# Four small jobs of a pipelined transformer block take other places in their iteration, and ScalarE's first work changes order

**Trace summary.** One profiled execution on the slowest core, in us unless ns is written; L12 is line 12 of the kernel. 1 busy time (PEld: TensorE's weight loads), 2 busy tenths in 40 slices (PEclk: granted clock), 3 DMA queues, 4 the chain that ended last, 5 costly groups with the idle time before them and its releaser, 6 DMA issues.

```text
span 1047.9 us, 25247 instructions
## 1 busy us (share of the span) xinstructions
PE 942.3 (90%) x8128; PEld 694.0 (66%) x8128; DVE 776.8 (74%) x2232; ACT 690.0 (66%) x1680; POOL 569.8 (54%) x1033
## 2 busy tenths in 40 slices
PE   7878999999899989999999998988889899999897
PEld 6755666666666656666666666655456889998575
DVE  3468898998888878988888988976534357964464
ACT  2327777777767767767776776766566577776663
POOL 1535555677757767666766667764356144555000
PEclk9969999999999989999999999998899999999999
DMA  3233333333333223333233333332143133321721
GB/s 90 69 110 85 93 105 101 88 92 108 109 92 94 86 84 105 115 96 92 84 104 101 111 90 87 94 85 87 39 139 97 41 95 100 85 75 54 201 81 41
DMA packets 103753, 97.01 MB, mean 93 GB/s; under 512 B 11205, under 2 KB 95447, under 8 KB 99015
## 3 DMA queue, kind: packets, MB, share of 16 engines
q1 hardware_dynamic: 92535, 82.69, 28.1%
q0 software_dynamic: 4576, 9.42, 2.7%
q10 hardware_dynamic: 6512, 3.29, 1.3%
HBM read 67.78 MB, written 26.71 MB: 90 GB/s over the span
## 4 chain that ended last, share of the span: by engine, by line
PE 60%; DVE 15%; DMA 8%; issue 5%; ACT 5%; SPq 3%; POOL 3%; ACTq 1%; DVEq 0%; POOLq 0%
PE bank L678 10%; PE bank L656 7%; DVE arena L1272 6%; PE bank L645 6%; PE bank L813 5%; PE bank L888 5%; PE bank L802 5%; PE bank L633 5%; PE bank L878 4%; DMA big<-split_qk 2%; PE bank L739 2%; DMA arena<-sorted_tokens 2%; PE bank L694 2%; DMA big<-max_parts 2%; PE bank L726 1%
## 5 line engine op out<-in xcount | busy, mean ns | idle before, releaser
L1272 DVE TENSOR_REDUCE arena<-bank 128x2 f32<-128x512 f32 x512 | 349.0, 684 | 101.5 <-PE bank L656 97.5
L957 ACT ACTIVATE arena<-bank 128x512 f32<-128x512 f32 x512 | 303.2, 602 | 147.0 <-PE bank L645 146.7
L656 PE MATMUL bank<-big 72*128 72x256 bf16 x1024 | 203.4, 282 | 19.2 <-DMA big<-split_qk 11.1
L645 PE MATMUL bank<-big 75*128 75x256 bf16 x1024 | 198.8, 276 | 3.2 <-issue 1.6
L656 PEld LDWEIGHTS bank<-big 72*128 72x128 bf16 x1024 | 87.0, 101 | 98.5 <-issue 33.5
L678 PE MATMUL bank<-arena 128*32 128x256 f32 x2048 | 141.5, 395 | 0.5 <-ACT arena L957 0.5
L1702 POOL DMA_INDIRECT moe_out<-arena x71 | 70.4, 991 | 86.3 <-DVE arena L1450 84.4
L645 PEld LDWEIGHTS bank<-big 75*128 75x128 bf16 x1024 | 98.8, 98 | 23.6 <-issue 6.1
L1087 ACT ACTIVATE arena<-bank,arena 128x128 f32<-128x128 f32 x284 | 81.0, 369 | 33.8 <-PE bank L878 33.8
L678 PEld LDWEIGHTS bank<-arena 128*32 128x32 f32 x2048 | 54.8, 112 | 50.0 <-issue 26.0
L633 PE MATMUL bank<-ident,arena 128*128 128x128 f32 x448 | 79.4, 284 | 5.5 <-DVE arena L1358 1.3
(11 more groups left out here) (198 smaller groups left out, 1847.7 us busy)
## 6 DMA issues: line engine op xcount, KB each, us to landing
big<-split_qk SPq DMA_DIRECT2D x192, 192.0 KB
split_qk<-arena SPq DMA_DIRECT2D x64, 192.0 KB, 2.3
arena<-sorted_tokens SPq DMA_DIRECT2D x71, 64.5 KB, 1.9
res<-in_x SPq DMA_DIRECT2D x32, 128.0 KB, 4.3
arena<-mod_rows SPq DMA_DIRECT2D x64, 64.0 KB, 2.9
arena<-mod_rows SPq DMA_DIRECT2D x32, 128.0 KB, 3.1
big<-in_w SPq DMA_DIRECT2D x16, 256.0 KB, 5.1
big<-moe_out SPq DMA_DIRECT2D x8, 512.0 KB, 7.0
```

The source lines that it names most:

```text
L645: last = pe.matmul(exp_bank[h % 2][:, k * S:(k + 1) * S], k_all[0:ALL_ROWS, buf, h, k * P:(k + 1) * P], q_all[0:ALL_ROWS, buf, h, :], star ...
L656: last = pe.matmul(max_bank[h % 2][:, q * S:(q + 1) * S], q_all[0:QK_ROWS, buf, h, q * P:(q + 1) * P], k_all[0:QK_ROWS, buf, h, :], start= ...
L957: act.activation(probs[:, probs_slot(t, slot), :], exp_bank[slot % 2][:], ACT.Exp, scale=ATT_SCALE).then_inc(exp_done, 1)
L1272: dve.tensor_reduce(neg_max[:, slot // HALF, :, slot % HALF], max_bank[slot % 2][:].rearrange("p (q k) -> p q k", q=TPB), AX.X, ALU.max, n ...
```

**Old kernel.**

- time, median of 3 runs: 1057.96 us (1057.5 to 1058.89)
- profiled execution: 1049.66 us, span 1047.9 us
- TensorE matmul busy: 942.3 us (90%)
- VectorE busy: 776.8 us (74%)
- ScalarE busy: 690.0 us (66%)
- GpSimd busy: 569.8 us (54%)
- mean granted TensorE clock: 0.971
- chain that ended last, by engine: PE 60%, DVE 15%, DMA 8%, issue 5%, ACT 5%

**Computes.**

```python
mod = (silu(c) @ wmod).reshape(32, 6, 1, 128)
sa, ca, ga, sb, cb, gb = ...                 # ga and gb are kept at least 0.25 from zero
h = layernorm(x) * (1 + ca) + sa
q, k, v = softmax(h @ Wq, -1), softmax(h @ Wk, -2), h @ Wv
x = x + ga * (q @ ((k^T v) * scale) / 128 @ Wo + bo)          # linear attention
h = layernorm(x) * (1 + cb) + sb
x2 = h + softmax_attention(ln1(h)) @ Wo2 + bo2               # 16 heads
xt = ln2(x2)
expert = argmax(softmax(xt @ gate_w))
ff = moe(xt, expert) * gate * coef0 + shared(xt) * coef1
x = x + gb * (x2 + ff)
```

**Patch.** The list of jobs has the transposed context (ctx_T) ahead of the transposed q and k (qk_T) in slot seven, on TensorE and ScalarE too; this exchanges the two jobs' banks. The projected matrix (lin_m) goes from slot twelve to slot eleven, on TensorE and VectorE. GpSimd counts the routed rows in slot ten instead of slot seven. At the start ScalarE does its first exponential before it issues the weights' transfers; the stores of the modulation rows are issued by SyncE, and the shared expert's weights are issued at the end of iteration one.

```diff
@@ -74,8 +74,8 @@
 
 JOBS = [
     ("x_T", FRONT, 0), ("v", SPREAD, 1), ("ctx_rows0", BACK, 2), ("max_T_hi", EXP, 3), ("ctx_rows1", BACK, 3),
-    ("qv", FRONT, 4), ("k", FRONT, 5), ("qk_T", FRONT, 7), ("ctx_T", BACK, 7), ("att_out", BACK, 8),
-    ("lin_ctx", FRONT, 10), ("max_T_lo", MAX, 10), ("lin_m", FRONT, 12), ("h_T", NORM, 12), ("moe_in_T", BACK, 13),
+    ("qv", FRONT, 4), ("k", FRONT, 5), ("ctx_T", BACK, 7), ("qk_T", FRONT, 7), ("att_out", BACK, 8),
+    ("lin_ctx", FRONT, 10), ("max_T_lo", MAX, 10), ("lin_m", FRONT, 11), ("h_T", NORM, 12), ("moe_in_T", BACK, 13),
     ("lin_out", FRONT, 14), ("qk", NORM, 14), ("logits", BACK, 15),
     ("rank", ROUTE, 15),
 ]
@@ -93,7 +93,7 @@
 ROUTED = [(0, 4), (4, 4), (8, 4), (12, 4), (16, 4), (20, 4), (24, 4), (28, 2), (30, 1), (31, 1)]
 ROUTE_AT = {first + n - 1 + ROUTE: g for g, (first, n) in enumerate(ROUTED)}
 ROUTE_OPS = 7
-PRE = {"top": 2, "key": 3, "rank_key": 4, "best": 5, "onehot": 6, "count": 7}
+PRE = {"top": 2, "key": 3, "rank_key": 4, "best": 5, "onehot": 6, "count": 10}
 
 
 FILL = 6
@@ -514,7 +514,10 @@
                                  ).then_inc(x_loaded, 16)
                 if active(t, FRONT):
                     b = t - FRONT
-                    if isinstance(b, int) and b == 0:
+                    if b == 0:
+                        sp.wait_ge(mods_ready, 3)
+                        for n, row in enumerate((2, 4, 3, 5)):
+                            sp.dma_start(mod_dram[:, n, :], mods[:, row, :]).then_inc(mods_stored, 16)
                         sp.wait_ge(mods_stored, 64)
                     wait_apart(sp, y_scaled, b)
                     wait_apart(sp, ga_loaded, 16 * b)
@@ -754,10 +757,6 @@
                     pe.wait_ge(oT_ready, 2 * b + 2)
                     n = slot - SLOT["ctx_rows0"]
                     transpose_tiles(t, f"ctx_rows{n}", [oT[:, g, n * P:(n + 1) * P] for g in range(HEADS // 4)])
-                if slot == SLOT["ctx_T"]:
-                    taken(pe, t, "ctx_rows0")
-                    taken(pe, t, "ctx_rows1")
-                    transpose_tiles(t, "ctx_T", [o_rows[:, n, :] for n in range(TPB)])
                 if slot == SLOT["att_out"]:
                     w = open_bank(t, "att_out")
                     taken(pe, t, "ctx_T")
@@ -828,6 +827,10 @@
                         scores(t - MAX, (r - MAX) % NBUF, slot)
                     if active(t, EXP):
                         scores_t(t - EXP, (r - EXP) % NBUF, slot)
+                    if active(t, BACK) and slot == SLOT["ctx_T"]:
+                        taken(pe, t, "ctx_rows0")
+                        taken(pe, t, "ctx_rows1")
+                        transpose_tiles(t, "ctx_T", [o_rows[:, n, :] for n in range(TPB)])
                     if active(t, FRONT):
                         front(t, slot)
                     if active(t, NORM):
@@ -911,19 +914,13 @@
 
         @block.scalar
         def _(act):
+            act.wait_ge(c_loaded, 16)
+            act.activation(c_exp, c_in, ACT.Exp, scale=-1.0).then_inc(silu_exp, 1)
             for dst, src in WEIGHTS:
                 act.dma_start(dst, src).then_inc(weights_loaded, 16)
-            act.wait_ge(c_loaded, 16)
-            act.activation(c_exp, c_in, ACT.Exp, scale=-1.0).then_inc(silu_exp, 1)
             act.wait_ge(half_ready, 1)
             act.activation(clean_rows[:], zero_col[:].unsqueeze(2).to_broadcast([P, CLEAN, ROW]), ACT.Copy
                            ).then_inc(slots_cleared, 1)
-
-            act.wait_ge(mods_ready, 3)
-            for n, row in enumerate((2, 4, 3, 5)):
-                act.dma_start(mod_dram[:, n, :], mods[:, row, :]).then_inc(mods_stored, 16)
-            for dst, src in SHARED_WEIGHTS:
-                act.dma_start(dst, src).then_inc(shared_loaded, 16)
 
             def shared_gelu(g, cs):
 
@@ -967,6 +964,9 @@
                             full(act, t, "ctx_rows1")
                         act.activation(oT[:, 0:2, :].rearrange("p g s -> p (g s)"), o_bank[0][:], ACT.Copy
                                        ).then_inc(oT_ready, 1)
+                    if active(t, BACK) and slot == SLOT["ctx_T"]:
+                        full(act, t, "ctx_T")
+                        free(act.activation(o_T[:], bank_of("ctx_T")[:, 0:S], ACT.Copy), "ctx_T")
                     if active(t, FRONT):
                         front(t, slot)
                     if active(t, NORM):
@@ -981,6 +981,9 @@
                         back(t, slot)
                     for unit in fill_turn(t, slot):
                         fill_unit(*unit)
+                if t == FRONT:
+                    for dst, src in SHARED_WEIGHTS:
+                        act.dma_start(dst, src).then_inc(shared_loaded, 16)
 
             def free(ins, name):
                 ins.then_inc(work_free[JOB[name] % 2], 1)
@@ -1046,9 +1049,6 @@
 
             def back(t, slot):
                 b = t - BACK
-                if slot == SLOT["ctx_T"]:
-                    full(act, t, "ctx_T")
-                    free(act.activation(o_T[:], bank_of("ctx_T")[:, 0:S], ACT.Copy), "ctx_T")
                 if slot == SLOT["moe_in_T"]:
                     full(act, t, "moe_in_T")
                     if b == 0:
```

**Predicted.** TensorE was taken to set the steady pace, about 21.3 us an iteration. Gains of 12, 19, 6 and about 3.5 us were summed to 40 us, less 10 us given back: 1028 us, range 1012 to 1046 us.

**Effect.** The kernel now needs 1.0% less time.

The changed kernel takes 1048.26 us (median of four runs, 1040.14 to 1056.57), the kernel before 1057.73 us beside it. The ratio is 0.9896, with a 95% interval of 0.985 to 0.9941: about 10 us faster, where 30 were forecast, and just above the forecast range. Of this kernel and of two of the experiments (the count alone, and all but the count) the runs spread by over 1.5%, and the ratios take the quicker ones, three of four, three of seven and nine of ten, while the medians given are of all runs. The profiled execution of the changed kernel is one of its slower ones (1051.07 us, span 1049.3 us), and that of before one of its quicker ones, so the two traces are compared stretch by stretch and not by their spans.

A forecast was written before the change was run, and what follows sets the result against it.

The forecast's parts named there:

- sum of 40 us: Whole kernel: gains from four recurring TensorE waits and the start, before 10 us are given back.
- gave back 10 us: Steady state: 10 us of gains lost, as VectorE is 88% busy and split q and k loads already end late.
- The two late loads: Loads of split q and k: fixed length, already ending late at times, 5.2 us in two waits.
- the way to the other side: Split q and k loads land just before needed every iteration; gains become waits, 1062 us; slower given chance 0.06.
- TensorE's own waits: Steady state: TensorE sets the pace, about 21.3 us an iteration, idle only in short waits recurring in nearly every iteration.
- The projected matrix in slot eleven: Routed input's transposes: VectorE frees their bank one row maximum (0.68 us) earlier; two thirds of 18.3 us go, 12 us.
- The context first in slot seven: Output projection's wait (11.4 us) and q and k transposes' wait (7.6 us) both go, 19 us.
- The count of the routed rows in slot ten: Low maxima's transpose waits 7.1 us for GpSimd where routed rows are counted ahead of it; 6 us go.
- The start: Exponential no longer behind eight issues, first normalised tile not behind ScalarE's stores and loads: about 3.5 us together.

The follow-up runs named there:

- the count alone: The kernel before with only the routed rows' count moved from slot seven to slot ten: 1043.9 us, ratio 0.9834 (0.9768 to 0.99).
- all but the count: The changed kernel with only the routed rows' count put back in slot seven: 1047.15 us, ratio 0.9952 (0.9926 to 0.9978).

**Why the prediction missed: the transfers' loop took back most of the gain.**

**The main cause.** The change saved nearly what the prediction's sum of 40 us said, but three quarters of it were lost to waits for transfers and to what follows them, because a closed loop of transfers through SyncE was only a little faster than the iteration of before. In each iteration SyncE issues the transfers of the high maxima, the stores of split q and k, their loads when the stores have landed, and the transfers of the low maxima; TensorE needs these for its next slot zero, and transposes the next high maxima for SyncE in slot three. In the kernel before SyncE sat idle for 0.81 us (the median) between the loads and the low maxima; in the changed kernel for 0.05 us, and TensorE's waits for the maxima's transfers rose from 1.9 to 15.0 us between 100 and 740 us. With the loop shortened, that is, with the high maxima's three issues moved into SyncE's wait for its stores, the change brings 36.1 us (1036.46 to 1000.39 us); without, 9.5 us (1057.73 to 1048.26 us). With three issues more in the loop it brings nothing that shows (1113.46 and 1116.08 us, one run each). Whether the issues themselves or the drain of the six queued loads sets the loop's length, no run separates, as moving issues moves the loads too.

**The step that failed.** The prediction gave back 10 us of its 40 for a fuller VectorE and for late loads. This term was mis-sized: it measured about 27 us, the difference of those two gains, and the runs put it down to the transfers' loop. The two late loads that it named (5.2 us) came in the last iterations, at 694 and 740 us, and told nothing of the pace ahead of them. VectorE was no limit: the same work of it ran at 20.65 us an iteration once the loop was shorter, as against 21.41 us in the changed kernel. The mechanism stood in the prediction as the way to the other side, that the loads land just before they are needed in every iteration and all the gain is lost; the slack could have been read beforehand from SyncE's timeline, where the time between a last issue and the next wait's end is the room that an iteration may lose.

**What set the pace.** That TensorE's own waits set the iteration of before was right: with SyncE's loop shortened it stayed at 21.18 us (21.37 us as the median before). Yet the transfers already cost it in the last iterations, and the shortened loop alone brought it from 1052.55 to 1036.46 us; for about a third of that, in the expert part, the cause stays open.

**The projected matrix in slot eleven**, forecast 12 us: the wait of the routed input's transposes fell from 18.3 to 14.0 us, and to 12.9 us with the loop shortened. VectorE now scales the projected matrix ahead of the routed input's normalised tile, and it is this tile that the transposes wait for (14.0 us in 27 waits). That slot seven lets TensorE arrive sooner, and so brings the wait back, is the likely reason; no run has slot eleven alone. Two thirds were forecast to go; about a quarter went.

**The context first in slot seven**, forecast 19 us: both waits went as said, the output projection's from 11.4 us to 0.8 and that of the transposes of q and k from 7.6 us to none. New waits for the row maxima of VectorE, 6.3 us against 1.1, took part of it. Over the iterations without a count the steps of slots seven and eleven are worth 0.53 us each with the loop shortened (21.18 to 20.65 us), 16 us over the thirty iterations in which 31 were forecast.

**The count of the routed rows in slot ten**, forecast 6 us: here the prediction had too little. It counted TensorE's wait behind the count, 1.40 us each time, and not what follows it. This is one of the five waits in the kernel before:

```profile
285.24 0.28 PE L664 MATMUL bank<-ident_half,arena 128*24 128x128 bf16 x2 [1.40 <-POOL arena L1566]
```

And this is the busy time after it in stretches of 2 us (busy and count of PE, PEld, DVE, ACT and POOL, granted clock, DMA share, GB/s):

```profile
286.00:288.00 2.00, 1.39 (x13) 1.03 (x11) 2.00 (x6) 1.90 (x5) 1.84 (x5) 0.99 0.50 162
288.00:290.00 2.00, 1.91 (x18) 0.89 (x18) 1.47 (x3) 1.18 (x3) 0.78 (x1) 0.50 0.49 148
290.00:292.00 2.00, 2.00 (x17) 1.27 (x10) 0.69 (x1) 0.43 (x1) 0.00 (x0) 0.66 0.03 4
```

The clock falls to 0.50, the lower of its two levels (1.2 GHz), and these rows come to about 3 us of it. The five iterations took 24.0 to 26.1 us where their neighbours took 21.2 to 21.7. With the loop shortened in both, they sum to 124.57 us without the change and 105.53 us with it: 19.0 us, of which 5 times 0.53 belong to the slots, so that the count is worth about 16 us. That the sum of 40 us nearly fits the 36 us measured is luck: this term was too small where that of the slots was too large.

The same happens after the waits that the change brings. In the changed kernel a wait of 1.71 us for the maxima ends at 395 us, and the stretches of 1 us that follow run at the lower level until 402:

```profile
395.12 0.40 PE L659 MATMUL bank<-big 72*128 72x256 bf16 x2 [1.71 <-DMA big<-max_parts]
```

```profile
396.00:397.00 1.00, 1.00 (x8) 0.59 (x10) 0.96 (x5) 0.59 (x1) 0.58 (x3) 0.50 0.43 88
...
401.00:402.00 1.00, 1.00 (x7) 0.94 (x6) 0.64 (x1) 0.60 (x1) 1.00 (x1) 0.50 0.00 0
402.00:403.00 1.00, 0.95 (x8) 0.52 (x7) 0.74 (x3) 0.27 (x1) 0.10 (x1) 0.90 0.00 0
```

That iteration took 25.22 us. So between iterations 6 and 32 the change exchanged five slow iterations behind the count for four of over 23 us behind late transfers. From iteration 32 to the first expert output, with waits for transfers of up to 3.90 us, the changed kernel took 6.8 us more than the kernel before, at a mean granted clock of 0.90 against 0.95. The Trainium skill, TensorE: Matmul & The Clock Gate, section "HAM oscillation — how this bites in real kernels", tells of the same course, waits for transfers after which TensorE goes on at the lower clock; the trace agrees in the course, with 0.50 after a wait of 1.71 us.

**The start**, forecast 3.5 us: the first matmul of q and v came 2.91 us sooner (16.73 against 19.64 us), and 4.52 us sooner with the loop shortened in both (14.75 against 19.27 us). Right in mechanism, and the forecast size lies between the two.

**What to carry to other kernels.**

Before waits are summed up as gains, look for the closed loop that turns once per iteration beside the busiest engine, through the queue that issues the transfers, and read its slack: the time that queue idles before its last issue of the iteration. A change that uses up that slack, as this one did (0.81 us to 0.05), gains little more until an issue is taken out of the loop, for instance into a wait for a store. And price a wait of TensorE with what the granted clock does after it, not with its length alone.

**What the runs showed of the hardware that was not expected.**

An issue of the loads of split q and k or of the maxima mostly held SyncE for 0.62 to 0.69 us, whether it moved 192 KB or 4 KB; the three, two, six and three issues (high maxima, stores, loads, low maxima) of one turn of its loop add up to about 9 of the 21 us (1.98 + 0.92 + 4.1 + 2.00). The Trainium skill, DMA: Bandwidth & Descriptors, section "Issuing engines are not separate DMA queues", calls the time to initiate a transfer "usually small relative to the DMA itself"; in this loop it is not small (three issues of maxima took 1.98 us, a store landed 2.35 us after its issue), and three issues more or moved decided over tens of us. How much of the about 5 us from the low maxima's last issue until TensorE could go on is queueing behind the loads was not separated.

In the kernel before, each of five waits of 1.40 us on TensorE was followed by the clock's lower level, four times for about 3 us and once for nearly 7; in the changed kernel one of 1.71 us was followed by nearly 7 us of it. It does not follow every time: with the loop shortened in the kernel before, the clock stayed at 1.00 after one of the five, and that iteration took 23.54 us. The five iterations took 17.5 us more than five of 21.2 us would, for 7.0 us of waits behind the count, so that here the wait is the smaller part of its cost.
